# Mean of normalised rows and router bias moved from TensorE to VectorE in a graph and expert kernel

### What is the reference?

```python
# block 2: router of every node (xs: the normalised rows, 3125 x 256)
w = softmax(xs @ Wr + br, axis=-1)              # 3125 x 8
...
# block 3: 16 relations
x = x + relu(segment_sum(gate * norm * (layernorm(x)[src] @ W[rel]), dst))
# block 4: one set of routing weights from the mean of the normalised rows
xn = layernorm(x)
logits = mean(xn, axis=0) @ Wr + br             # 8 numbers
...                                             # two experts are picked and run on all rows
```

### What does the change do?

The mean: VectorE adds each normalised row tile to `row_sum`, 128x256, which is cleared once; the last tile adds only its real rows. At the end two products with a column of ones sum over the partitions. The ten mean products of each chunk go, with the two that opened and the two that closed the sums in PSUM, and with VectorE's wait for them before it overwrites `rows`. The additions run one row behind the normalisation, and after the last row of a chunk two follow.

The router's bias: it is loaded to all partitions, and VectorE adds it to a chunk's logits before the softmax. `minus_src` moves into a region of `union` to make room.

```diff
-    minus_src = sb("minus_src", [P, SUBS])
+    minus_src = union[:, 2560:2976]
-    br0 = sb("br0", [1, E0])
+    br0 = sb("br0", [P, E0])
+    row_sum = sb("row_sum", [P, D])
-        sp.dma_start(br0[:, :], a["L0_ffn_br"].rearrange("(o e) -> o e", o=1)).then_inc(ld_bn, 16)
+        sp.dma_start(br0[:, :], a["L0_ffn_br"].partition_broadcast(P)).then_inc(ld_bn, 16)
...
         def router(c):
             for u in range(CHUNK):
                 at = ps[:, 7, D + u * E0:D + (u + 1) * E0]
-                pe.matmul(at, ones[0:1, :], br0[:, :], start=True, stop=False)
                 for h in range(HALVES):
-                    mm = pe.matmul(at, mix_xs(c)[:, h, u * P:(u + 1) * P], wr0[:, h, :], start=False, stop=(h == 1))
+                    mm = pe.matmul(at, mix_xs(c)[:, h, u * P:(u + 1) * P], wr0[:, h, :], start=(h == 0), stop=(h == 1))
...
-        def mean_products(c):
-            for u in range(CHUNK):
-                k = c * CHUNK + u
-                pe.wait_ge(ln_row[3], k + 1)
-                for h in range(HALVES):
-                    mm = pe.matmul(ps[:, 6 + h, 0:1], rows[:, u, h * P:(h + 1) * P], row_mask[:, k:k + 1],
-                                   start=False, stop=False, skip_group_check=True)
-            mm.then_inc(mean_mm, 1)
...
-        for h in range(HALVES):
-            pe.matmul(ps[:, 6 + h, 0:1], ident[:, :], zero_f[:, 0:1], start=True, stop=False, skip_group_check=True)
...
-                if means < CHUNKS and t == last_sub(5 * means + 4) + 36:
-                    mean_products(means)
-                    means += 1
...
-            for c in range(means, CHUNKS):
-                mean_products(c)
...
+        pe.wait_ge(row_added, TILES)
         for h in range(HALVES):
-            mm = pe.matmul(ps[:, 6 + h, 0:1], ident[:, :], zero_f[:, 0:1], start=False, stop=True,
-                           skip_group_check=True)
+            mm = pe.matmul(ps[:, 6 + h, 0:1], row_sum[:, h * P:(h + 1) * P], ones[:, 0:1], start=True, stop=True)
...
-            once.done(v.tensor_reduce(top, logits, AX_X, ALU.max))
-            v.tensor_tensor(prob, logits, over, ALU.subtract).then_inc(rout_max, 1)
+            once.done(v.tensor_tensor(prob, logits, br0[:, :].unsqueeze(1).to_broadcast([P, CHUNK, E0]), ALU.add))
+            once.done(v.tensor_reduce(top, prob, AX_X, ALU.max))
+            v.tensor_tensor(prob, prob, over, ALU.subtract).then_inc(rout_max, 1)
...
             if u == 0 and c:
                 v.wait_ge(rows_copied, c * CHUNK)
-                v.wait_ge(mean_mm, c)
...
             v.tensor_scalar(rows[:, u, :], x_res[:, k, :], mean[:, u:u + 1], rstd[:, u:u + 1],
                             ALU.subtract, ALU.mult).then_inc(ln_row[3], 1)
+            if u:
+                row_into_sum(k - 1)
+            if u == CHUNK - 1:
+                row_into_sum(k)
+
+        def row_into_sum(k):
+
+            n = TAIL if k == TILES - 1 else P
+            v.wait_ge(ln_row[3], k + 1)
+            v.wait_ge(row_added, k)
+            v.tensor_tensor(row_sum[0:n, :], row_sum[0:n, :], rows[0:n, k % CHUNK, :], ALU.add).then_inc(row_added, 1)
...
+        v.memset(row_sum[:, :], 0.0)
```

More of the change, by code:

```diff
@@ L298, in _build @@
     cleared = sem("cleared")
+    row_added = sem("row_added")
     src_act, off_steps = sem("src_act"), sem("off_steps")
@@ L912, in _ @@
         pe.wait_ge(gate_ready, CHUNKS)
-        for h in range(HALVES):
-            pe.matmul(ps[:, 6 + h, 0:1], ident[:, :], zero_f[:, 0:1], start=True, stop=False, skip_group_check=True)
         with pe.If_eq(pe.to_reg(narrow), 1):
-            tile, i, means = 0, 0, 0
+            tile, i = 0, 0
             for t in range(SUBS + 1 + HALVES * RELS):
@@ L939, in _ @@
                     tile_product(tile, i)
-                if tile % CHUNK == CHUNK - 1:
-                    mean_products(tile // CHUNK)
+        pe.wait_ge(row_added, TILES)
         for h in range(HALVES):
-            mm = pe.matmul(ps[:, 6 + h, 0:1], ident[:, :], zero_f[:, 0:1], start=False, stop=True,
-                           skip_group_check=True)
+            mm = pe.matmul(ps[:, 6 + h, 0:1], row_sum[:, h * P:(h + 1) * P], ones[:, 0:1], start=True, stop=True)
         mm.then_inc(mean_mm, 1)
@@ L1741, in _ @@
                         chunk_row(c, u)
-        v.wait_ge(mean_mm, CHUNKS + 1)
+        v.wait_ge(mean_mm, 1)
         v.tensor_scalar(mean_t[:, :], ps[:, 6:6 + HALVES, 0], 1.0 / N_NODES, None, ALU.mult).then_inc(mean_ev, 1)
```

### Where does the old version spend its time?

The page is one execution under the profiler, slowest core; times in us unless marked ns, Lnnn a source line. Parts: engine busy times, 40 slices in busy tenths (PEclk is TensorE's granted clock), DMA queues, the critical chain, the costliest instruction groups (busy, mean ns, idle before and its releaser), DMA issues.

```text
span 2426.0 us, 31820 instructions
## 1 busy us (share of the span) xinstructions
PE 2217.3 (91%) x10936; PEld 1631.6 (67%) x10983; DVE 1127.3 (46%) x3023; ACT 616.0 (25%) x1129; POOL 813.0 (34%) x984
## 2 busy tenths in 40 slices
PE   4247999999999999999999999699999999998997
PEld 3113444465455556777777778589999999996776
DVE  6986777800000001333333433377667676762122
ACT  0055656521120000323233333301112121112221
POOL 1287888811113000000000000376666666650200
PEclk9998999999999999999999999799999999998999
DMA  4001121134113322000000001243333333321000
GB/s 110 0 1 55 67 97 42 45 104 128 58 41 108 109 79 73 0 1 12 7 6 11 1 24 45 70 110 97 91 95 93 95 93 95 95 56 36 11 22 21
DMA packets 110241, 139.85 MB, mean 58 GB/s; under 512 B 16113, under 2 KB 95930, under 8 KB 109962
## 3 DMA queue, kind: packets, MB, share of 16 engines
q1 hardware_dynamic: 86842, 79.72, 10.5%
q0 software_dynamic: 19968, 57.96, 8.8%
q10 hardware_dynamic: 3280, 0.21, 0.1%
HBM read 110.69 MB, written 27.16 MB: 57 GB/s over the span
## 4 chain that ended last, share of the span: by engine, by line
PE 81%; DVE 6%; issue 4%; POOL 3%; ACT 2%; DVEq 2%; DMA 1%; SPq 0%; PEld 0%; POOLq 0%; PEldq 0%
PE ps L663 21%; PE ps L875 14%; PE ps L892 11%; PE ps L796 7%; PE ps L813 7%; PE ps L836 6%; PE ps L990 4%; PE ps L976 3%; PE ps L685 3%; PE ps L642 1%; DVE hbs L1407 1%; POOL hau L501 1%; DVEq L1416 1%; DVE slot L1407 1%; PE ps L774 1%
## 5 line engine op out<-in xcount | busy, mean ns | idle before, releaser
L559 POOL DMA_INDIRECT hau<-node_table,idx_src x416 | 396.4, 953 | 985.8 <-issue 865.5
L875 PE MATMUL ps<-hbs,hau 128*128 128x256 f32 x1600 | 407.2, 380 | 0.0
L892 PE MATMUL ps<-hau 128*128 128x192 f32 x1664 | 339.5, 331 | 22.0 <-issue 15.7
L892 PEld LDWEIGHTS ps<-hau 128*128 128x128 f32 x1664 | 294.1, 192 | 45.5 <-issue 17.0
L875 PEld LDWEIGHTS ps<-hbs,hau 128*128 128x128 f32 x1600 | 295.1, 191 | 22.6
L1602 DVE TENSOR_TENSOR hau<-ps,hau 128x384 f32 x416 | 231.0, 555 | 167.9 <-PE ps L892 155.9
L663 PE MATMUL ps<-slot,hau 128*128 128x512 bf16 (+2 forms) x1179 | 245.0, 352 | 3.9 <-DVE slot L1407 2.9
L1557 DVE SCALAR_TENSOR_TENSOR hbs<-ps,rout,hbs 128x256 f32<-128x256 f32 x200 | 89.0, 480 | 324.2 <-PE ps L796 324.2
L1145 ACT ACTIVATE slot<-ps,bn_t,bn_s 128x640 f32<-128x640 f32 x160 | 141.0, 884 | 271.2 <-PE ps L813 152.9
L1111 ACT ACTIVATE hau<-zero_bf 128x4096 f32<-128x4096 bf16 x25 | 90.2, 3615 | 464.3 <-PE ps L875 464.3
L501 POOL TENSOR_SCALAR hau<-iota_w,hau 128x128 bf16<-128x128 f32 x236 | 174.3, 746 | 83.2 <-PE ps L644 49.9
(11 more groups left out here) (276 smaller groups left out, 2697.7 us busy)
## 6 DMA issues: line engine op xcount, KB each, us to landing
slot<-counts SPq DMA_DIRECT2D x4, 3200.0 KB, 12.5
hbs<-counts SPq DMA_DIRECT2D x3, 3200.0 KB, 12.4
hau<-node_table,idx_src POOLq DMA_INDIRECT x416, 2.8
counts<-slot SPq DMA_DIRECT2D x2, 3200.0 KB, 11.5
counts<-hbs SPq DMA_DIRECT2D x2, 3200.0 KB, 11.6
hbs<-in_x SPq DMA_DIRECT2D x2, 3072.0 KB
counts<-slot SPq DMA_DIRECT2D x2, 2400.0 KB, 9.2
hbs<-counts SPq DMA_DIRECT2D x2, 2400.0 KB, 10.6
```

Source lines behind the costliest of these rows:

```text
L559: g.indirect_dma_start(out=ring[:, q % SLOTS, t % 4, :], out_offset=None, in_=node_table[:, :], in_offset=bass.IndirectOffsetOnAxis(ap=idx ...
L875: mm = pe.matmul(ps[:, 4 + tile % 2, 0:D], sums[:, h * RELS + r, p0:p0 + P], rw[h][:, r, :], start=(i == 0), stop=(i == HALVES * RELS - 1))
L892: mm = pe.matmul(ps[:, t % 4, h * MW:(h + 1) * MW], ring[:, q % SLOTS, t % 4, h * P:(h + 1) * P], spots[:, t % MBUF, :], start=True, stop= ...
```

### How long did it take before?

| | before |
|---|---|
| time, median of 3 (lowest to highest) | 2428.3 us (2426.51 to 2430.05) |
| the profiled execution's own time | 2427.78 us |
| its span | 2426.0 us |
| TensorE busy | 2217.3 us (91%) |
| VectorE busy | 1127.3 us (46%) |
| chain that ended last, share of TensorE | 81% |
| chain that ended last, share of VectorE | 6% |

### What happened to the run time?

The kernel now needs 1.3% less time.

The change made the kernel faster: 2396.83 us against 2427.68 us in the same comparison, a ratio of 0.9871 with a 95% interval of 0.9859 to 0.9883.

A forecast was written before the change was run, and what follows sets the result against it. The prediction took TensorE to bound the kernel in both stages the change touches. Its terms, 7.7 (router) + 8.6 (mean) - 1 (tail), gave about 15 us saved: 2413 us, between 2406 and 2422.

The forecast's parts named there:

- That TensorE bounds both stages, so that what leaves it leaves the end time: Router to end of relation stage: TensorE busy nine tenths or more of nearly every slice, so its savings shorten the kernel.
- The router, 25 tiles that lose a bias product of 0.31 us each, 7.7 us: In the router, each of 25 tiles loses its bias product, 0.31 us before the next product: 7.7 us saved.
- The mean, four batches of products at 2.15 us, 8.6 us: Four of five batches of mean products sit in TensorE's busy stream, 2.15 us each: 8.6 us saved.
- VectorE's additions hide: Router additions, about 1 us, off the path; 25 mean additions of 0.4 to 0.5 us, lag absorbed by four PSUM buffers.
- The tail, the mean about even and 1 us lost behind it by a clock that recovers late: End of relation stage: additions lengthen VectorE's chain 2 to 3.5 us, closing products about even; late clock recovery loses 1 us.
- The way to a slower time: Additions break VectorE's lead each chunk, TensorE stalls 3 to 5 us four times, clock recovers late: about 2432 us; slower: 0.04.

### Why was the prediction right in direction and half the size?

**The main cause.** The change saved 30.9 us (2427.7 to 2396.8), some 19 of them by narrow products (one or eight columns) that TensorE no longer makes in its busy stream, and some 12 by a clock that no longer falls behind them: the prediction had the first part at 16.3 us and put the second at nothing. The clock's part was shown by moving the products without removing one: with the router's products set tile by tile between the experts' output products, and the mean's row by row between the sub-groups, the falls were gone and the kernel took 2420.7 us in place of 2428.6. Making the router's remaining products twice in the kernel after brought the falls back behind all four routers and cost 23.0 us, of which 8.9 us are output products behind the routers that weren't touched (27.1 us in place of 18.2).

**That TensorE bounds both stages, so that what leaves it leaves the end time: right.** The expert stage lost 19.3 us, the relation stage 12.4 us. With only the router's bias moved the kernel took 2408.2 us, with only the mean moved 2417.0 us, against 2428.6 before; the two savings, 20.4 and 11.6 us, make 32.0 us, about the whole.

**The router, 25 tiles that lose a bias product of 0.31 us each, 7.7 us: the step that failed most.** The stage gave 19.3 us, and two things were missed.
- The 0.31 us was the distance from the bias product to the product behind it. A router's five tiles took 4.20 us before and 2.15 us after, so a tile lost 0.41 us, not 0.31: the weight products of a tile took 0.54 us (1070.90 to 1071.44) between bias products and take 0.43 us (2.15 / 5) in a row. That is 8.8 us for the last four routers (2.05 + 2.46 + 2.05 + 2.22), 0.6 us of it because the clock fell before two of them had ended. The first router, whose mean clock is 0.52 before and 0.50 after, lost 2.8 us (7.02 to 4.26), 2.5 of them behind the point from which the table counts the stage.
- The outputs behind the router were no term of the sum. They took 6.25, 7.50, 6.25 and 6.07 us before and 4.56 us after, because the granted clock fell to 0.50 behind each of these routers: 1.69 + 2.94 + 1.69 + 1.51 = 7.8 us. Together 8.8 + 2.5 + 7.8 = 19.1 us, nearly the 19.3 us of the stage.

**The mean, four batches of products at 2.15 us, 8.6 us: right as a term, not whole.** Behind two of the four batches the clock fell as well. Eight sub-group instructions took 2.76 us behind the first (1743.05) and 1.55 us behind the second, without a fall (1871.28), and four relation instructions 1.54 against 1.03 us: 1.7 us for this fall. The instructions behind the third batch lose as much, which makes 3.4 us for both. 8.6 + 3.4 = 12.0 of the 12.4 us measured.

**The clock was looked at in the wrong place.** The prediction named it for the tail and for stalls, where TensorE idles, and had no term for it where TensorE runs on. There the signs were in the trace of before: the twenty output instructions take 4.48 us elsewhere and 6.25 us behind the router, and the granted clock of that stretch is 0.73.

**VectorE's additions hide: right.** They take 0.42 us in the middle (estimate 0.4 to 0.5), and TensorE's waits for VectorE inside the relation stage are 6.2 us against 6.1 us, the one at its start left out.

**The tail, the mean about even and 1 us lost behind it by a clock that recovers late: met in size, the 1 us by luck.** From VectorE's last add into the residual rows to the mean it takes 10.0 us in place of 9.8. The five additions lengthen the chain from 2.94 to 5.66 us, and the closing products start without the 1.6 us of idle time that they had, 0.80 us earlier after the first row; a wait of 0.99 us between these products and VectorE's step for the mean (1.15 us with only the mean moved), which no run explains, takes that back. The transposes behind, where the loss was looked for, became faster, 8.52 us in place of 9.01. The 1.0 us lost behind the mean can't be put down to the change: with only the router's bias moved, where TensorE still sums the mean, the same stretch takes 212.6 us, against 211.2 before and 212.2 after.

**The way to a slower time** needed stalls of TensorE of 3 to 5 us at each chunk. There were none, as the 6.2 us of waits show.

What sets the clock is only partly settled. Ahead of the fall at the second router TensorE is busy for 4.20 of 4.20 us by the profile, so the busy share gave no sign of it. The profiles, one of each kernel, say: behind or at the end of 4.2 to 5 us of the router's products it fell each time (the last four routers before, with only the mean moved, and with the products made twice), behind 2.15 us of them never (the last four after, and with only the bias moved); behind 2.15 us of the mean's products, with one column, it fell two times of four before, and one of four with only the bias moved. The Trainium skill, "TensorE: Matmul & The Clock Gate", section "What's actually happening", says of the hardware monitor that it sets the clock "based on how busy the PE has been recently". The two levels agree with the 1.00 and 0.50 here; a fall behind 4.20 of 4.20 busy us doesn't, as the profile counts busy time, and the measurement decides. What the monitor counts stays open.

### What carries over to other kernels?

Cost a run of narrow products by what stands behind it too: compare the same dense instructions right after the run with those elsewhere (here 6.25 against 4.48 us), and read the granted clock of that stretch. If the clock falls there, making the run shorter can pay more than its own length, and even spreading the same products between dense ones can pay (7.9 us here). A reduction that an engine with slack can do, with one product at the end, can then be worth more than its instructions (12.0 us here for 8.6 us of products).

### What was not expected of the hardware?

The clock fell with TensorE without a gap in the profile, at 4.20 of 4.20 us busy, and behind mean batches of equal length (2.15 us) it fell only sometimes, two of four.

The weight products of a tile took 0.54 us between bias products with a single row, and 0.43 us in a row without them.

At the end of the relation stage an addition of VectorE took 0.95 us beside a GpSimd addition, where 0.42 us is usual. The Trainium skill, "SBUF — State Buffer", section "Who interferes with whom", says that a VectorE instruction with two SBUF inputs contends with a GpSimd instruction that reads SBUF; the 0.95 us agrees, though no run here moved the GpSimd additions away.
